# Order of loads in the token and query sections of an eight-core transformer layer: block sums behind the stores, own tiles at two in three steps, four token tiles ahead of the first weights, normalisation of the first seven tiles in their own round

## The edit

Five orders change, and no arithmetic does. `load_sum(3..11)` moves behind the stores of own tiles in SyncE's order, and ScalarE sums those blocks after its last own tile. Own tile `it` is taken up in projection step `OWN_AT[it]` = 1, 2, 4, 5, 7, 8, 10, 11 instead of 1 to 8, transposed one step later and evicted two steps later. All loads of the key-value down-projection `wdkv` wait for the fourth token tile, where each waited for one of the first four. The bias and normalisation of a token tile move back by a round from the eighth tile on instead of from the fourth. The loads of `wukv` 1 to 3 in attention go behind `ssr` blocks 4, 14 and 24 instead of 2, 4 and 6.

```diff
--- before.py
+++ after.py
@@ -61,6 +61,8 @@
 V_AFTER = (1, 2, 4, 5, 7, 8, 10, 11, 13, 14, 15)
 S_AFTER = (3, 8, 14, 19, 25, 31)
 XR = 6
+LAG = 7
+OWN_AT = [1 + 3 * it // 2 for it in range(8)]
 
 FILL_AT = {1 + k * 35 // 30: (2 + k // 2, 2 * (k % 2)) for k in range(30)}
 
@@ -295,14 +297,14 @@
             load_sum(u)
         load_own(2)
         load_own(3)
-        load_sum(3)
         for it in range(4, NQT):
             load_own(it)
             store_own(it - 4)
-            load_sum(it)
         for it in range(4, NQT):
+            load_sum(it - 1)
             store_own(it)
-            load_sum(it + 4)
+        for u in range(7, NU):
+            load_sum(u)
         e.wait_ge(qp_mm, 2 * QCD)
         for b in range(NV):
             if b >= V_RING:
@@ -391,7 +393,8 @@
 
     def pool_prog(e):
         for cc in range(KVCD):
-            e.wait_ge(x_in[cc], 16)
+            if cc == 0:
+                e.wait_ge(x_in[3], 16)
             e.dma_start(out=wdkv[:, cc, :, :].rearrange("p f c -> p (f c)"), in_=wdkv_d[cc]).then_inc(wk_in[cc], 16)
         def load_query_weight(n):
             if n < 5:
@@ -418,8 +421,8 @@
             if b >= S_RING:
                 e.wait_ge(p_s, 2 * (b - S_RING + 1))
             e.dma_start(out=ssr[:, b % S_RING, :], in_=scale_blocks[S_FIRST + b]).then_inc(s_in[b % S_RING], 16)
-            if b in (2, 4, 6):
-                load_kv_weight(b // 2)
+            if b in (4, 14, 24):
+                load_kv_weight(1 + b // 10)
         e.wait_ge(pv_mm, NT * HN)
         for j in range(2):
             e.dma_start(out=sgb[:, j, :], in_=scale_blocks[G_FIRST + j]).then_inc(pg_in[j], 16)
@@ -473,15 +476,15 @@
                 e.activation(out=lnv[:, i:i + 1], in_=mv[:, i, 1:2], func=AF.Ln, bias=EPS).then_inc(ll_s, 1)
                 e.wait_ge(ll_s, i + 1)
                 e.activation(out=rstd[:, i:i + 1], in_=lnv[:, i:i + 1], func=AF.Exp, scale=-0.5).then_inc(ls_s, 1)
-            if i < 3 or i >= 4:
-                j = i if i < 3 else i - 1
+            if i != LAG:
+                j = i if i < LAG else i - 1
                 e.wait_ge(nb_v, j + 1)
                 if j >= 3:
                     e.wait_ge(tp_mm, 2 * (j - 2))
                 e.activation(out=xntb[:, j % 3, :], in_=xrs[j % XR][:], func=AF.Identity, scale=rstd[:, j:j + 1],
                              bias=nbias[:, j:j + 1]).then_inc(xn_s, 1)
-                if j >= 5:
-                    dkv_evac(j - 5)
+            if i >= 6:
+                dkv_evac(i - 6)
         for d in range(NKC - 5, NKC):
             dkv_evac(d)
         for it in range(NQT):
@@ -495,9 +498,9 @@
             if it >= 1:
                 e.wait_ge(xq_v, it)
             e.activation(out=xqi[:], in_=xnq[:], func=AF.Identity, scale=scq[:, c]).then_inc(xqr_s, 1)
-            if it >= 1:
+            if 1 <= it < 4:
                 abs_full(it - 1, usum[(it - 1) % 3][:], p_in[(it - 1) % 3], 16 * ((it - 1) // 3 + 1), p_u)
-        for u in range(NQT - 1, NU):
+        for u in range(3, NU):
             abs_full(u, usum[u % 3][:], p_in[u % 3], 16 * (u // 3 + 1), p_u)
 
         def abs_half(i):
@@ -606,8 +609,8 @@
                 b.then_inc(bq_v, 1)
                 e.wait_ge(bq_v, i + 1)
                 e.bn_aggr(out=mv[:, i, :], in_=bst[:, i % 2, :, :].rearrange("p c s -> p (c s)")).then_inc(bn_v, 1)
-            if i < 3 or 4 <= i <= NKC:
-                j = i if i < 3 else i - 1
+            if i != LAG and i <= NKC:
+                j = i if i < LAG else i - 1
                 e.wait_ge(ls_s, j + 1)
                 e.scalar_tensor_tensor(out=nbias[:, j:j + 1], in0=mv[:, j, 0:1], scalar=-1.0, in1=rstd[:, j:j + 1],
                                        op0=ALU.mult, op1=ALU.mult).then_inc(nb_v, 1)
@@ -657,17 +660,19 @@
             e.tensor_copy(out=dst_q, in_=banks[(2 * n + half) % 4]).then_inc(qp_ev, 1)
 
         for n in range(QCD):
-            if 1 <= n < NQT + 1:
-                own_scale(n - 1)
+            if n in OWN_AT:
+                own_scale(OWN_AT.index(n))
             q_evac(n, 0)
-            if 1 <= n < NQT + 1:
-                own_round(n - 1)
+            if n in OWN_AT:
+                own_round(OWN_AT.index(n))
             q_evac(n, 1)
-            if 3 <= n < NQT + 3:
-                own_evac(n - 3)
+            if n - 2 in OWN_AT:
+                own_evac(OWN_AT.index(n - 2))
         for n in range(QCD, QCD + FD):
             q_evac(n, 0)
             q_evac(n, 1)
+            if n - 2 in OWN_AT:
+                own_evac(OWN_AT.index(n - 2))
 
         def abs_half(i):
             b, half = divmod(i, 2)
@@ -1106,8 +1111,8 @@
                                   rhs=src[:, fc, half * 512:(half + 1) * 512],
                                   start=(fc == 0), stop=(fc == nch - 1))
                 mm.then_inc(qp_mm, 1)
-            if 2 <= n < NQT + 2:
-                own_transpose(n - 2)
+            if n - 1 in OWN_AT:
+                own_transpose(OWN_AT.index(n - 1))
         e.wait_ge(xt_v, 2 * NQT)
         e.wait_ge(c_in, 32)
         qsel, zsel = [], []
```

## What the kernel has to compute

```python
xn = _layernorm(x, axis=-1)                      # x: 2 x 4096 x 2048
q  = xn @ w_dq.T @ w_uq.T                        # 2048 -> 1536 -> 2048
kv = xn @ w_dkv.T @ w_ukv.T                      # 2048 -> 512 -> 4096
attn = softmax(q k^T / sqrt(128) + causal mask) v @ w_out.T
scale_w = mean(|w|)                              # one number for each of gate, up, down
wq = clip(round(w / scale_w), -1, 1) * scale_w
xq = clip(round(xn * 127 / max|xn|), -128, 127) * max|xn| / 127
ffn = bitlinear(silu(bitlinear(xn, gate)) * bitlinear(xn, up), down)
x = x + attn + ffn
```

## Where the time went without the edit

| what | value |
|---|---|
| time, median of 3 (lowest to highest) | 2258.02 us (2257.67 to 2260.11) |
| profiled execution: its time, span of the slowest core | 2258.59 us, 2257.1 us |
| spans of the eight cores | 2246.1 to 2257.1 us |
| TensorE busy | 2160.2 us (96%) |
| VectorE busy | 1407.9 us (62%) |
| ScalarE busy | 1321.5 us (59%) |
| chain that ended last: TensorE, DMA, VectorE | 86%, 6%, 5% |
| in that chain: DMA of `xo`, DMA of `xr` | 2%, 1% of the span |
| token section, query section of the slowest core | to about 182 us, 182 to 380 us |

### Its profile

How to read it: one execution, slowest core, us unless ns; L and a number is a source line. 1 busy time by engine, 2 the same in 40 slices (tenths; PEclk the granted TensorE clock), 3 DMA queues, 4 the chain that set the end, 5 groups by cost and what they waited for, 6 DMA issues and landing times.

```text
span 2257.1 us, 41985 instructions; the slowest of 8 cores (2246.1 to 2257.1 us)
## 1 busy us (share of the span) xinstructions
PE 2160.2 (96%) x13596; PEld 1132.6 (50%) x13596; DVE 1407.9 (62%) x2001; ACT 1321.5 (59%) x1603; POOL 114.9 (5%) x218
## 2 busy tenths in 40 slices
PE   3999699999999998999999999999998999999998
PEld 2554345667777775444444444444443444444443
DVE  6974423778888886777777777777765543322221
ACT  3664410777888775777777777777723365332220
POOL 0000000000000000000000000000001100000000
PEclk9999899999999999999999999999999999999999
DMA  9887982898888856999999899999739977965551
GB/s 266 243 229 185 238 211 66 234 319 296 295 296 287 295 207 208 318 305 308 302 305 306 303 306 306 303 304 306 226 87 259 277 270 265 305 225 198 207 201 54
DMA packets 88142, 571.11 MB, mean 253 GB/s; under 512 B 10050, under 2 KB 10050, under 8 KB 25474
## 3 DMA queue, kind: packets, MB, share of 16 engines
q1 hardware_dynamic: 58210, 392.52, 52.6%
q0 software_dynamic: 29728, 175.91, 26.4%
HBM read 547.42 MB, written 48.23 MB: 264 GB/s over the span
## 4 chain that ended last, share of the span: by engine, by line
PE 86%; DMA 6%; DVE 5%; issue 2%; ACT 1%; DVEq 0%; SPq 0%; ACTq 0%; POOLq 0%
PE pp L1240 34%; PE pp L1361 13%; PE pp L1076 5%; PE pp L1351 5%; PE pp L1105 5%; PE pp L1192 4%; PE pp L1138 4%; PE pp L1142 4%; PE pp L1299 3%; PE pp L1167 3%; DMA xo<-xk 2%; DMA aos<-aob 2%; PE pp L1165 2%; DMA xr<-xk 1%; PE pp L1370 1%
## 5 line engine op out<-in xcount | busy, mean ns | idle before, releaser
L517 ACT ACTIVATE ptile<-pp 128x512 bf16<-128x512 f32 (+3 forms) x576 | 305.8, 561 | 202.6 <-PE pp L1171 145.4
L1240 PE MATMUL pp<-xqfm,tw 128*128 128x512 f16 x1024 | 241.9, 379 | 0.2 <-issue 0.2
L1240 PE MATMUL pp<-tsum,ws 128*128 128x512 f16 x1024 | 241.9, 379 | 0.0
L1240 PE MATMUL pp<-xqfm,ws 128*128 128x512 f16 x1024 | 231.6, 379 | 0.0
L574 ACT ACTIVATE td2i<-dst,thr 128x2048 int16<-128x2048 f32 x48 | 96.1, 2002 | 209.6 <-PE pp L1361 160.4
L1192 PE MATMUL pp<-vg,ptile 128*128 128x129 bf16 x2112 | 215.3, 221 | 0.2 <-ACT ptile L517 0.2
L675 DVE TENSOR_REDUCE accTw<-svr 128x1 f32<-128x1024 f32 x160 | 193.5, 1210 | 4.6 <-DMA svr<-wgt 4.5
L1192 PEld LDWEIGHTS pp<-vg,ptile 128*128 128x128 bf16 x2112 | 154.5, 98 | 64.0 <-issue 7.9
L935 DVE TENSOR_SCALAR td<-td2i 128x2048 bf16<-128x2048 int16 x48 | 33.3, 695 | 215.8 <-ACT td2i L574 215.8
L1361 PE MATMUL pp<-hqa,td 128*128 128x512 bf16 x748 | 163.4, 379 | 1.7 <-DVE hst L1008 1.7
L557 ACT ACTIVATE twi<-gst,thr 128x2048 int16<-128x2048 f32 x62 | 124.1, 2002 | 69.2 <-PE pp L1240 69.2
(11 more groups left out here) (182 smaller groups left out, 3430.1 us busy)
## 6 DMA issues: line engine op xcount, KB each, us to landing
gst<-wgt SPq DMA_DIRECT2D x64, 1024.0 KB, 8.1
ust<-wut SPq DMA_DIRECT2D x64, 1024.0 KB, 9.6
dst<-wdt SPq DMA_DIRECT2D x64, 1024.0 KB, 5.5
sgb<-wdt POOLq DMA_DIRECT2D x58, 1024.0 KB, 6.7
svr<-wgt SPq DMA_DIRECT2D x52, 1024.0 KB, 9.1
ssr<-wut POOLq DMA_DIRECT2D x36, 1024.0 KB, 9.0
xr<-xk SPq DMA_DIRECT2D x32, 1024.0 KB, 9.3
hs<-hst POOLq DMA_DIRECT2D x30, 1024.0 KB, 5.6
```

Source lines behind the costliest of these rows:

```text
L517: e.activation(out=ptile[:, n % 4, q0:512], in_=banks[3 + n % 3][:, q0:512], func=AF.Exp, scale=SCALE, bias=EXPB).then_inc(ex_s, 1)
L1240: mm = e.matmul(out=banks[bank_no], lhsT=weights[:, fc, :], rhs=tokens[:, :, fc, :], start=(start and fc == 0), stop=(fc == 7), skip_group ...
```

## On the chip

The edit saved 1.3% of the run time.

| | before | after |
|---|---|---|
| median (lowest to highest) | 2257.85 us (2257.07 to 2260.11) | 2229.48 us (2227.93 to 2231.67) |
| ratio, 95% interval | | 0.9873 [0.9856, 0.9891] |
| profiled execution | 2258.59 us | 2228.57 us |
| spans of the eight cores | 2246.1 to 2257.1 us | 2220.4 to 2227.0 us |

A forecast was written before the change was run, and what follows sets the result against it. The prediction took TensorE as the limit wherever loads keep up, with three places where they don't: query section, start and early attention. Their gains, 18 + 2 + 2 = 22 us, gave 2236 us, range 2227 to 2247 us.

The forecast's parts named there:

- the query section: TensorE waits there 18.2 us for evictions of late own tiles; 18 of 21 us, clock included, expected to go.
- the lower clock: Around the query section's waits, granted clock down to 0.76 over 10.37 us of busy time, worth another 2 to 3 us.
- late projection weights: In the query section, sums move into its second half, so late projection weights may cost a little; no size given.
- The start: Token tiles at the kernel's start: fourth in by about 19 us instead of 22, part given back, 2 us gained.
- Early attention: Early attention, 3.4 us of 20 idle at clock 0.83: loading `wukv` further apart should save about 2 us.
- The other side: DMA short by volume; own tiles wait, postponed sums and three `wukv` loads each cost some 4 us; 2270 us, slower 0.03.

## Looking back

### Why the prediction was right, and its terms too small

**The main cause** is the query section. Before, TensorE waited 18.2 us there on core 2 for evictions of the core's own tiles, whose loads came late, and these waits are gone: the section takes 176.0 us instead of 195.2, which is 19.2 of the 27.5 us by which the mean span of the eight cores fell. The prediction named this stretch, this wait and this cause: own tiles late on a saturated DMA, among sums of weight blocks that nobody needed yet. The longest own-tile load fell from 31.3 to 15.5 us.

Two parts of the change share this gain. In one profiled execution each, the section took 187.2 us with the sums put back in their old order, 183.5 us with the old pace of one own tile a step put back, and 195.5 us with both. Over all counted executions the mean span of the cores was 2233.3, 2232.7 and 2243.8 us, against 2224.1 us for the kernel after as measured for the result. So each part is worth some 9 to 11 us (2233.3 - 2224.1 and 2232.7 - 2224.1; 2243.8 - 2232.7 and 2243.8 - 2233.3), one on top of the other, and neither is clearly the larger. The order takes transfers out of the way; the pace puts the deadline of each load later. With the pace put back alone, the last own tile still landed 19.8 us after its issue, and TensorE waited 5.84 us for it.

Before the experiments I took the order to carry most of it; the rival was that ScalarE's and VectorE's chain of 9.2 us a tile was too slow for a projection step of 7.8 us. Both were too simple: the 9.2 us contain one of ScalarE's sums, and without it the tiles kept 7.8 us. The order moved two things, the loads of the sums and ScalarE's work on them, and no run separated these two. One more transfer that isn't needed yet lies across the last own tiles in all these kernels, the first block of `wukv` (issued at 227.34 us before and at 222.07 us after, 21.1 and 18.5 us to land); no run moved it.

**The size of this term** was 18 us forecast, of the 21 seen in waits and clock. On core 2 it was 198.5 - 176.2 = 22.3 us. TensorE's waits account for 18.2 + 1.1 - 1.9 = 17.4 of them, so some 5 us are the lower clock, where the prediction put 2 to 3 us: it read the clock from one window (0.76 from 260 to 280 us) and left out its neighbours, which before the change read

```profile
240.00:260.00 20.00, 11.41 (x57) 5.61 (x55) 4.90 (x9) 5.99 (x4) 1.06 (x2) 0.88 1.01 242
...
280.00:300.00 20.00, 18.95 (x87) 8.56 (x86) 6.36 (x10) 6.34 (x8) 1.06 (x2) 0.94 0.93 274
```

Estimated by the prediction's own reckoning, busy time times missing clock, the three windows give 11.41 x 0.12 + 10.37 x 0.24 + 18.95 x 0.06 = 5.0 us. Nothing was lost to late projection weights, which the prediction had allowed for.

**The start** was forecast at 2 us and gave 4.5. The forecast counted 3 us for the fourth tile, which was right (19.04 instead of 21.99 us), and then had part of it given back before the seventh, because the weights come later. That step failed: the seventh tile's statistics begin 4.25 us earlier (35.92 instead of 40.17 us). The sum of bytes is the same, but the weights are needed only chunk by chunk once the first matmul runs, and they can land later: 20.6 us after their issue in the median instead of 15.7, and issued later. On core 2 all four chunks had landed by 37.5 us before, ahead of the seventh tile; now three of them land behind it, the last at 50.5 us. With only the weights' loads put back the first matmul began 5.9 us later; with only the normalisation put back the query section began at the same 177.0 us. So the gain is the loads' alone, and the earlier bias and normalisation do nothing for the time. With the old loads the start was even later with it (46.6 us) than without (45.2 us); a cause that the trace offers is that VectorE then waits 0.69 us for ScalarE in each of the seven rounds ahead of the eviction, where it did so in the first three alone before, but this was not tried by itself.

**Early attention** was forecast at 2 us and gave 4.5 (514.8 to 510.3 us). The three weight loads put back close together made it 516.6 us. The forecast had the place and the cause right. It saw 3.4 idle us in one window of 20 us and a clock of 0.83 in it, took only 2 us for all of it, since DMA would stay full, and counted nothing for the clock. Idle time and clock of that one window together make, as an estimate, 3.4 + 16.62 x 0.17 = 6.2 us, close to the 6.3 us that the three loads cost when they were put back.

**The other side**, that DMA is short by volume and the postponed sums hold up TensorE later, didn't come: the last sum was taken up 17 us later than before, the loads behind it ran on into the stretch from 320 to 340 us, where DMA moved 245 GB/s instead of 99, and TensorE was busy there for 19.89 of 20 us. So there was room. The three spread loads didn't cost a stall each either, as attention as a whole became shorter.

In sum the forecast was 22 us and the result 28.4 us. All three places were right and all three terms too small, the first against the mean by little (18 and 19.2 us). In two of them the reason is the same: a stall was priced by its wait, and the slower clock around it was left out or counted in one window alone.

The Trainium skill, "DMA: Bandwidth & Descriptors", section on queues, rings and completion order, states that a DMA engine goes round-robin between the queues that have work. The start fits this: after the change, token tiles came 3.4 us apart alone ((19.04 - 8.76) / 3) and 5.6 us apart on average ((35.92 - 19.04) / 3) while the weights of another queue were in flight. The rows show that the two slow each other, not in which turns they were served.

### What to carry to other kernels

Where a transfer that is needed now and one that is needed later share a saturated DMA, order them by deadline, and look for a later stretch with a low DMA share to put the second one in. An early load and a late deadline are two separate levers on the same wait, and here they added up, some 10 us each. Price a stall of TensorE by the stretch until the clock is back, not by the wait alone.

### What the runs showed of the hardware

The clock after a stall cost more than expected. With the pace put back, TensorE waited 5.84 us, and its next 512-column matmuls, in the timeline of core 2, stood 0.43 us apart, against 0.216 us (a step of 32 in 6.91 us) in the same section of the kernel after:

```profile
260.61 0.15 PEld L1110 LDWEIGHTS pp<-xnofm,wring 128*128 128x128 bf16 x1 [0.27 <-issue]
261.04 0.15 PEld L1110 LDWEIGHTS pp<-xnofm,wring 128*128 128x128 bf16 x1 [0.28 <-issue]
261.46 0.15 PEld L1110 LDWEIGHTS pp<-xnofm,wring 128*128 128x128 bf16 x1 [0.28 <-issue]
```

Each weight load goes with one matmul, so these starts show 512 columns in 0.43 us, 1.2 GHz, the lower of the two levels; the granted clock from 260 to 280 us is 0.91 on average, and 1.00 from 280 us on. The Trainium skill, "TensorE: Matmul & The Clock Gate", Part 1, has it that an idle array is throttled to half the clock and that activity releases it; the trace agrees in that the lower level follows a wait and ends while TensorE is busy.
